# K2 cleared in slices, x loaded during attention, weights' map and block maxima reordered, in a graph-attention and mixture-of-experts kernel

## What was changed

- `project`: GpSimd clears `K2` and writes the ones of `K2` and `V` in 13 slices, each after VectorE's last value half of that chunk, in place of three operations over the whole before the projection.
- `attend`: the identity's two float16/bfloat16 copies on ScalarE come behind the first four mask pieces in place of ahead of them. In the last chunk x is loaded into `spare`, in three transfers behind the weight pieces of the first three steps. On TensorE the second block of maxima of a group comes behind the group's first score tile, not straight behind the first block.
- `mix`: x1 lies in `spare` and isn't loaded; the copy of the `upper` table stands before the gate on ScalarE; `map_facts(1)` stands between the first layers of the first two blocks.

```diff
 # project, gpsimd
-            g.memset(K2[:, :, :], 0.0).then_inc(consts, 1)
-            g.wait_ge(consts, 1)
-            g.memset(K2[DK:DK + 1, :, :], 1.0).then_inc(consts, 1)
-            g.wait_ge(consts, 2)
-            g.memset(V[:, :, :, DK:DK + 1], 1.0).then_inc(consts, 1)
-            g.wait_ge(consts, 3)
+            for c in range(CHUNKS):
+                g.wait_ge(v_free, c * 2 + 4)
+                at = slice(c * C, (c + 1) * C)
+                if c:
+                    g.wait_ge(consts, c * 3)
+                g.memset(K2[:, :, at], 0.0).then_inc(consts, 1)
+                g.wait_ge(consts, c * 3 + 1)
+                g.memset(K2[DK:DK + 1, :, at], 1.0).then_inc(consts, 1)
+                g.wait_ge(consts, c * 3 + 2)
+                g.memset(V[:, c * 2:c * 2 + 2, :, DK:DK + 1], 1.0).then_inc(consts, 1)
+            g.wait_ge(consts, 3 * CHUNKS)
 # attend, sync, in pair_of_steps
                     load_weights(s + 1)
+                    if last and s % H < len(X_LOADS):
+                        first, end = X_LOADS[s % H]
+                        sp.dma_start(spare[:, 2 * first * D:2 * end * D].rearrange("p (t d) -> p t d", d=D),
+                                     x.rearrange("(t p) d -> p t d", p=P)[:, 2 * first:2 * end, :]).then_inc(x_in, 16)
...
 # attend, scalar
-            a.wait_ge(eye_in, 16)
-            a.activation(ident[:, :], prob[:, 0, 0:P], ACT.Copy)
-            a.activation(identb[:, :], prob[:, 0, 0:P], ACT.Copy).then_inc(const_a, 1)
...
                     a.activation(masks[0][:, turned, at], spare[:, at], ACT.Identity, bias=lift[:, 0:1],
                                  scale=MASKED).then_inc(piece_done, 2)
+                if not turned:
+                    a.wait_ge(eye_in, 16)
+                    a.activation(ident[:, :], prob[:, 0, 0:P], ACT.Copy)
+                    a.activation(identb[:, :], prob[:, 0, 0:P], ACT.Copy).then_inc(const_a, 1)
 # attend, tensor, in pair_of_steps
-                        if g != 6:
-                            max_blocks()
+                        at_once = blocks[:0] if g == 6 else blocks[:1]
+                        max_blocks(at_once)
                         scored = the_step(u + (g + 1) // NG)
                         for i in range(GROUPS[(g + 1) % NG]) if scored else ():
                             score(scored[0], scored[1], scored[2], scored[3], (g + 1) % NG, i)
-                            if g == 6 and i == 1:
-                                max_blocks()
+                            if i == (1 if g == 6 else 0):
+                                max_blocks(blocks[len(at_once):])
+                        if not scored:
+                            max_blocks(blocks[len(at_once):])
 # mix, scalar
-            for (first, end), loaded in zip(X_LOADS, x_in):
-                tiles = slice(2 * first, 2 * end)
-                a.dma_start(x1[:, tiles, :], x.rearrange("(t p) d -> p t d", p=P)[:, tiles, :]).then_inc(loaded, 16)
...
             a.wait_ge(const_in, 80)
+            a.wait_ge(tables_in, 16)
+            a.activation(upper[:, :], table("upper"), ACT.Copy).then_inc(tables_half, 1)
...
-            a.wait_ge(tables_in, 16)
-            a.activation(upper[:, :], table("upper"), ACT.Copy).then_inc(tables_half, 1)
 # mix, tensor
-            for n in range(2):
-                first(n, n, experts[n])
+            first(0, 0, experts[0])
             map_facts(1)
+            first(1, 1, experts[1])
```

More of the change, by code:

```diff
@@ L389, in _, with attend @@
             project_chunk(CHUNKS - 1, 0)
-def attend(nc, adj, adj_t, eye, q_dram, K, K2, V, spare, att_dram, w_all, w_dram):
+def attend(nc, x, adj, adj_t, eye, q_dram, K, K2, V, spare, att_dram, w_all, w_dram):
     with ExitStack() as ctx:
@@ L435, in attend @@
         diag_done = sem("diag_done")
+        x_in = sem("x_in")
         w_in, w_halves, w_stored = sem("w_in"), sem("w_halves"), sem("w_stored")
@@ L536, in _ @@
             sp.wait_ge(stage_in, 32 * ((CHUNKS - 1) * H + 1))
+            sp.wait_ge(x_in, 16 * len(X_LOADS))
             sp.wait_ge(w_in, 16 * (CHUNKS * H + 1))
@@ L821, in pair_of_steps, with max_blocks @@
                             row_turn(s + 1)
-                        def max_blocks():
-                            for b in blocks if other else ():
+                        def max_blocks(some):
+                            for b in some if other else ():
                                 if b == 0 and ahead + u == 2:
@@ L840, in _, with mix @@
             written_out(pair_of_steps)
-def mix(nc, x, att_dram, xn_dram, y_dram, table_values, gb1, gb2, w_dram, be1, be2, before, out):
+def mix(nc, spare, att_dram, xn_dram, y_dram, table_values, gb1, gb2, w_dram, be1, be2, before, out):
     with ExitStack() as ctx:
@@ L853, in sem @@
             return ctx.enter_context(nc.semaphore(name))
-        x1 = sb("x1", [P, TILES, D], F32)
+        assert TILES * D == 2 * N
+        x1 = spare[:, :].rearrange("p (t d) -> p t d", t=TILES)
         w1 = sb("w1", [P, 2, E, KT, HID], F16)
@@ L948, in mix @@
         small_in, const_in = sem("small_in"), sem("const_in")
-        x_in = [sem(f"x_in{i}") for i in range(len(X_LOADS))]
         att_in = [sem(f"att_in{i}") for i in range(TURNED)]
@@ L1074, in _ @@
         def _(v):
-            for (first, end), loaded in zip(X_LOADS, x_in):
[L1076 to L1088, removed]
+            for t in range(TILES):
+                v.wait_ge(proj_done, t + 1)
+                v.tensor_tensor(x1[:, t, :], proj[:, t % 2, 0:D], x1[:, t, :], ALU.add).then_inc(x1_done, 1)
+                v.wait_ge(x1_done, t + 1)
+                v.bn_stats(stats[:, t, :], x1[:, t, :]).then_inc(norm["stats"], 1)
+                if t == EARLY_TILES.stop - 1:
+                    normal.variance(v, 0, EARLY_TILES)
+                    normal.reciprocal_deviation(v, 0, EARLY_TILES)
+                    v.sem_inc(norm["xl"], 2)
+                c, part = divmod(t - EARLY_TILES.stop, 2)
+                if 0 <= c < ROWS:
+                    (normal.centre, normal.low)[part](v, c, c % 2)
             normal.variance(v, 1, LATE_TILES)
@@ L1411, in gat_moe @@
     att_dram = nc.dram_tensor("att_dram", [CHUNKS, 2, P, 2, H * DK], F16, kind="Internal").ap()
[L1413 to L1416, removed]
     xn_dram = nc.dram_tensor("xn_dram", [N + P, 2 * D], F16, kind="Internal").ap()
     y_dram = nc.dram_tensor("y_dram", [TOP * N + BLOCKS * P, D], F32, kind="Internal").ap()
-    mix(nc, x, att_dram, xn_dram, y_dram, table_values, gb1, gb2, w_dram, be1, be2, before, out)
+    with nc.sbuf_tensor("spare", [P, 2 * N], F32) as spare:
+        with (nc.sbuf_tensor("K", [P, H, N], F16) as K, nc.sbuf_tensor("K2", [P, 2, N], F16) as K2,
+              nc.sbuf_tensor("V", [P, TILES, H, VW], F16) as V):
+            project(nc, x, adj, w_qk, w_v, eye, q_dram, K, K2, V, spare)
+            attend(nc, x, adj, adj_t, eye, q_dram, K, K2, V, spare, att_dram, w_all, w_dram)
+        mix(nc, spare, att_dram, xn_dram, y_dram, table_values, gb1, gb2, w_dram, be1, be2, before, out)
 def kernel(**inputs):
```

## What the kernel has to compute

```python
x = x + gnn(layernorm(x), adj)        # 8 heads of width 64
x = x + moe(layernorm(x))             # 8 experts, top 2, hidden 512

def gnn(x, adj):
    k, q, v = x @ Wk[h], x @ Wq[h], x @ Wv[h]          # for each head h
    a = q @ k.T / 8 - 1e16 * (1 - maximum(adj, eye))
    return sum_h(softmax(a) @ v @ Wo[h])

def moe(x):
    g = softmax(relu(x @ gw1 + gb1) @ gw2 + gb2)
    w, e = top_k(g, 2); w = softmax(w)
    return sum_k(w[k] * (gelu(x @ we1[e[k]] + be1) @ we2[e[k]] + be2))
```

## Where the time went without the edit

| what | us |
|---|---|
| median of 3 runs | 2295.83 (2294.4 to 2296.14) |
| the profiled execution's own time | 2294.99 |
| its span | 2293.2 |
| TensorE matmul busy | 2089.8 (91%) |
| VectorE busy | 1914.5 (83%) |
| ScalarE busy | 1737.1 (76%) |
| GpSimd busy | 884.4 (39%) |
| first matmul of the projection starts at | 34.37 |
| first matmul of attention starts at | 155.84 |
| last matmul of attention starts at | 1909.62 |
| first matmul of `mix` starts at | 1924.03 |

### One profiled run, no edit

The page is one execution under the profiler, slowest core; times in us unless marked ns, Lnnn a source line. Parts: engine busy times, 40 slices in busy tenths (PEclk is TensorE's granted clock), DMA queues, the critical chain, the costliest instruction groups (busy, mean ns, idle before and its releaser), DMA issues. The chain is left out here.

```text
span 2293.2 us, 60132 instructions
## 1 busy us (share of the span) xinstructions
PE 2089.8 (91%) x23681; PEld 1713.0 (75%) x23682; DVE 1914.5 (83%) x4445; ACT 1737.1 (76%) x2520; POOL 884.4 (39%) x994
## 2 busy tenths in 40 slices
PE   3969999999999999999999999999999996618993
PEld 2647888888888888888888888888888884517882
DVE  6658999999999999999999999999999983674445
ACT  2458989898898989899898989989898882304441
POOL 3003443434343443434344343434344341107771
PEclk9989999999999999999999999999999997759997
DMA  5883333333334333333333333333333217836666
GB/s 141 181 212 93 92 108 92 101 100 103 98 91 109 88 102 98 104 97 100 101 87 105 96 106 95 101 100 93 103 91 108 46 39 173 173 149 127 150 149 217
DMA packets 266467, 259.21 MB, mean 113 GB/s; under 512 B 162464, under 2 KB 226336, under 8 KB 265440
## 3 DMA queue, kind: packets, MB, share of 16 engines
q1 hardware_dynamic: 250016, 217.23, 37.6%
q0 software_dynamic: 7568, 21.24, 3.2%
q10 hardware_dynamic: 8624, 17.17, 2.1%
HBM read 143.35 MB, written 38.54 MB: 79 GB/s over the span
## 5 line engine op out<-in xcount | busy, mean ns | idle before, releaser
L697 ACT ACTIVATE prob<-scores 128x768 f32<-128x768 f32 (+1 forms) x832 | 726.9, 874 | 40.0 <-PE scores L769 24.3
L767 PE MATMUL scores<-Q,K 128*128 128x256 f16 x2704 | 738.2, 273 | 0.2 <-ACT prob_hl L699 0.2
L768 PE MATMUL scores<-Q,K 128*128 128x256 f16 x2704 | 738.1, 273 | 0.0
L548 POOL TENSOR_TENSOR prob_hl<-prob,prob_hl 128x768 f16<-128x768 f32 x208 | 344.2, 1655 | 1017.6 <-ACT prob_hl L699 1017.6
L699 ACT ACTIVATE prob_hl<-scores 128x768 f16<-128x768 f32 (+1 forms) x832 | 730.6, 878 | 0.0
L610 DVE TENSOR_TENSOR prob_hl<-prob,prob_hl 128x768 f16<-128x768 f32 (+1 forms) x624 | 675.7, 1083 | 57.8 <-ACT prob_hl L699 56.4
L783 PE MATMUL outp<-V,prob_hl 128*128 128x129 f16 x5408 | 585.4, 221 | 2.8 <-DVE prob_hl L610 2.1
L785 PE MATMUL outp<-V,prob_hl 128*128 128x65 f16 x5408 | 563.5, 193 | 0.0
L597 DVE CUSTOM_DVE_ANT_0 ring<-ring,mask 128x512 f32<-128x512 f32 (+1 forms) x784 | 498.5, 672 | 38.3 <-PE ring L746 29.2
L783 PEld LDWEIGHTS outp<-V,prob_hl 128*128 128x128 f16 x5408 | 490.0, 97 | 25.4 <-DVE prob_hl L610 3.0
L746 PE MATMUL ring<-K,Q 128*128 128x512 f16 (+1 forms) x1456 | 482.7, 370 | 26.0 <-DVE blockmax L597 7.5
(11 more groups left out here) (170 smaller groups left out, 2092.5 us busy)
## 6 DMA issues: line engine op xcount, KB each, us to landing
K<-K SPq DMA_DIRECT2D x104, 416.0 KB, 4.0
stage<-in_adj SPq DMA_DIRECT2D x97, 416.0 KB, 3.3
stage<-in_adj_t SPq DMA_DIRECT2D x97, 416.0 KB, 4.3
w<-in_w_all SPq DMA_DIRECT2D x105, 85.0 KB, 3.0
w_dram<-w SPq DMA_DIRECT2D x104, 85.0 KB, 2.6
w<-w_dram ACTq DMA_DIRECT2D x4, 2048.0 KB, 14.0
q_dram<-qk SPq DMA_DIRECT2D x52, 128.0 KB, 2.4
K<-qk SPq DMA_DIRECT2D x52, 128.0 KB, 2.5
```

The source lines that it names most:

```text
L548: g.tensor_tensor(prob_hl[:, i, LO, 0:cols], prob[:, i, 0:cols], prob_hl[:, i, HI, 0:cols], ALU.subtract).then_inc(pool_lo_done, 1)
L697: a.activation(prob[:, g % 2, 0:cols], scores[:, g % 2, 0:cols], ACT.Exp)
L767: pe.matmul(o, K[:, h, t * P:(t + 1) * P], Q[:, parity, h, :], start=True, stop=False)
L768: pe.matmul(o, K2[:, u, t * P:(t + 1) * P], Q2[:, u, :], start=False, stop=False)
```

## A guess before measuring

Each of four stages has its own bound: VectorE's chain at the start, TensorE's waits for block maxima in attention. 10.5 - 2 + 1 + 21 + 10 + 2 + 1.5 = 44 us, from 2295.8 to 2252 us, range 2228 to 2277 us.

## On the chip

New time over old: 0.9907, so faster.

The changed kernel takes 2274.53 us (median of 4 runs, 2272.84 to 2275.78) against 2295.98 us before: a ratio of 0.9907, with a 95% interval of 0.989 to 0.9924. It is 21.5 us faster, about half of the 44 us that were forecast; the time lies near the upper end of the stated range of 2228 to 2277 us. Where the time was won can be read from how far the changed kernel is ahead when it reaches the same instruction.

What follows compares the result with a forecast made beforehand.

Steps and rivals of the forecast that it cites:

- I expect 0.2 us a step, 104 steps: 21 us: In attention, one score tile (0.33 us) fills TensorE's single waits before a group's second block of maxima: 21 us won.
- VectorE's wait for blocks, 30.5 us in 1,500 us: In attention, VectorE waits only 30.5 us for blocks, so it has little idle time to give.
- The way that the prediction feared most: In attention, the second block comes late for VectorE: 0.66 us a step, 69 us, kernel 2342 us; slower had chance 0.05.
- The clears: At the projection's start, without GpSimd's whole clears VectorE's chain ends some 10.5 us earlier; 2 us given back for slices.
- The loads of x: After attention, x loaded earlier shortens TensorE's 14.22 us idling for first turned rows and VectorE's later gaps: 10 us won.
- The small terms: Mask start at attention's start 1 us, weights' map moved 2 us, upper triangle copied earlier 1.5 us.
- Attention's start: The first mask begins without the identity's landing, but the first maxima wait for four mask pieces: 1 us won.
- the copy of the table: After attention, copying the upper triangle earlier starts the counts earlier: 1.5 us won.
- the map: The weights' map (3.24 us) moves from ahead of the second layer to the gap before the second first layer: 2 us.
- the clears' price: In the projection, sliced clears beside VectorE's work on the next chunk give back 2 us.
- the loads' share: After attention, loading x earlier was to win 10 us.

## Review

### Why the prediction was half right

**The main cause of the measured gain** is in two places outside attention's steps. With GpSimd's whole clears put back ahead of the projection alone, the kernel took 2281.1 us, 6.6 us more than the changed kernel's 2274.5 us; with the three loads of x put back at the start of the last stage alone it took 2282.8 us, 8.3 us more. With the old order of the block maxima alone it took 2277.5 us, 2.9 us more. These sum to 17.8 us of the 21.5 us. The earlier copy of the table (1.8 us), the earlier map (1.7 us) and the earlier mask (1.1 us) were read from the traces before and after alone.

**The step that failed: "I expect 0.2 us a step, 104 steps: 21 us".** The prediction took TensorE's waits for block maxima, 91.3 us in 1,500 us, for time that a score tile in the gap would give back. The waits did go, to 8.1 us, but the step became only 0.02 us shorter (16.635 us to 16.612 us), and with the old order put back alone the waits returned to 90.2 us for 2.9 us of time. TensorE reached its next hand-over sooner and stood there: its weight loads now wait 48.3 us for low halves. All these waits lie between ScalarE's copy out of a step's result and TensorE's turn of the next row maxima (a small matmul with the identity), 9.9 us of the step, and the end of that stretch is set by a chain over ScalarE (exponentials) and VectorE (low halves and block maxima, then the negated row maxima). ScalarE shows it too: its wait for the turned maxima grew from 66.7 us to 78.7 us with the new order and was 66.2 us with the old one put back.

Three cuts test this. With 0.36 us a step of weighing left out of TensorE, all of it ahead of the turn, the kernel won 3.7 us of 37; the rest came back as waits of 0.41 us a step for the row maxima. With 0.39 us a step left out of VectorE it won 8.4 us, with 0.42 us left out of ScalarE 13.9 us. About 0.20 us of VectorE's cut (three of six low halves) and 0.26 us of ScalarE's (five of eight exponentials) stand ahead of the turn, where the traces show 0.08 us and 0.13 us won. By this estimate 40% and 50% of what was left out there came back as time, against 12% (0.04 us) of TensorE's. So TensorE's stream is slack ahead of the turn. Behind it, it isn't shown to be: the 6.75 us from the turn to the copy out stayed the same in every kernel, and the traces show no wait of TensorE in them.

The size of the waits was also read too high. A weight load can wait while the matmul ahead of it still runs. In the kernel before, two pairs of blocks in one step, the first without a wait and the second with a wait of 0.23 us inside it, take 0.59 us and 0.69 us:

```profile
1001.07 0.59 PE L746 MATMUL ring<-K,Q 128*128 128x512 f16 x2
...
1003.02 0.69 PE L746 MATMUL ring<-K,Q 128*128 128x512 f16 x2
...
1003.31 0.10 PEld L746 LDWEIGHTS ring<-K,Q 128*128 128x128 f16 x1 [0.23 <-DVE blockmax L597]
```

The prediction took VectorE's wait for blocks, 30.5 us in 1,500 us, as a sign that VectorE had little idle time to give, and priced the order all the same. The larger part of VectorE's idle time there is hand-over from ScalarE, 41.6 us before and 42.8 us after, and the new order leaves it alone. The way that the prediction feared most, that the second block comes late for VectorE and costs 69 us, didn't come about: VectorE's wait for blocks fell to 24.3 us.

**The clears: right, the price mis-sized.** The 10.5 us at the start came out as 10.5 us. Two us were given back in the forecast, 3.8 us in fact: nine of the 13 slices stand beside VectorE's two centring operations, which take 1.42 us in place of 0.73 us, and the usual chunk takes 8.82 us in place of 8.13 us. The Trainium skill, page SBUF — State Buffer, section "SBUF: two separate sides", says of the pair of ports that VectorE and GpSimd share that it is an exclusive lock when VectorE's operation is in a 2-port perf mode, and that whichever of the two starts first gets it for the whole instruction. The trace agrees for the whole clear: an operation that takes 0.17 us alone started 0.05 us behind a clear of 5.64 us and took 5.61 us. It shows no perf mode, and it fits the slices less plainly: there the centring operation starts 0.14 us ahead of the clear (63.62 us and 63.76 us) and is still the one that takes longer, while the clear keeps its 0.52 us.

**The loads of x: right in kind, 7.3 us in place of 10 us by the trace.** The term counted on the first turned rows coming sooner, since TensorE idled 14.22 us for them beside the loads. They didn't: the wait is 14.96 us without the loads. Only the gaps among the tiles behind closed: from first to last addition of x, 43.8 us became 36.6 us, and 42.6 us again with the loads put back. With the loads back TensorE also waited 3.70 us again for turned rows behind its first tiles. What the first turned rows wait for was not isolated.

**The small terms came out near their forecasts** by the traces; no run undid them. Attention's start won 1.1 us (1 forecast), the copy of the table 1.8 us (1.5), the map 1.7 us (2). With 21 us for the order replaced by the measured 2.7 us, the 44 us become 26 us; the clears' price takes 2 us more and the loads' share 3 us, which gives the 21 us by which the changed kernel is ahead in the trace.

**What stays open:** no run left work out of TensorE behind the turn, so that its stream sets those 6.75 us is argued from the absence of waits. GpSimd's two low halves of a step, which TensorE also waits for (19.1 us, and 37.6 us with VectorE relieved), were not tested either. And with the loads of x put back the medians say 8.3 us, while in that run's trace the last addition comes only 5.6 us later.

### What to carry to other kernels

A wait on the busiest engine is worth its time only if that engine's stream is what the others wait for at that place of the loop. Before it is priced, follow one period of the loop on each engine from hand-over to hand-over: an engine can be slack in one part and set the length of the next. A cut of a few tenths of a microsecond on each engine measures this, if it lies in the part in question. A background operation on GpSimd doesn't become free by being sliced. Here the slices start behind a signal that also starts the VectorE operations that they lengthen; a place beside other operations may cost less, which no run tested.

### What the runs showed of the hardware

Clearing one partition of 6,656 columns took GpSimd as long as clearing 128 (5.64 us and 5.63 us), and in slices of 512 columns both take 0.52 us. The sliced clears sum to more than the whole ones, 13 times 0.52 us being 6.8 us against 5.6 us.

With the sliced clears, VectorE's centring operations, with SBUF operands and a scalar each, went from a median of 406 ns to 690 ns; those that stand beside a slice for 0.6 us or more take 0.69 to 0.81 us. The low halves of queries and keys, which read PSUM, show no such thing, but few are tried: six stand beside a slice, five of them for under 0.2 us, and all take 0.67 to 0.69 us, as elsewhere.
